# Seven 128-feature up products and a 64-row last down chunk in the second expert layer

### Which function is being tuned?

```python
x = x + ga * _L1_attn_ref(h, ...)
h = _layernorm(x, axis=-1) * (1 + cb) + sb
x = x + gb * _L1_ffn_ref(h, gate_w, w1, w2, w3)

# _L1_ffn_ref
gates = jnp.zeros((T, 8)).at[rows, top_i].set(top_w)
for e in range(8):
    hid = jax.nn.silu(x @ w1[e].T) * (x @ w3[e].T)     # 448 features each
    out = out + hid @ w2[e].T * gates[:, e:e + 1]
```

### Which lines change?

The 448 gate and 448 up features are together cut into seven chunks of 128. The first weight buffer holds 512 columns: gate features 0 to 383, then a mixed chunk with the last 64 up features (partitions 0 to 63 of its product) and the last 64 gate features (partitions 64 to 127). The second holds up features 0 to 383. SiLU becomes two instructions, the second of which reads partitions 64 to 127 of PSUM and writes partitions 0 to 63. The multiplication becomes two as well. The down product has three chunks of 128 rows and one of 64. The down weights are loaded on all 128 partitions (zeros fill the last chunk's unused rows).

```diff
+TAIL = F1 - 3 * 128
+WA, WB = F1 + TAIL, F1 - TAIL
-    w_now = [buf(f"f_w_now{q}_", [P, 2, F // (1 if layer else 2)]) for q in range(2)]
+    w_now = [buf(f"f_w_now{q}_", [P, WA + WB if layer else F]) for q in range(2)]
+    split = WA if layer else F // 2
...
# VectorE: weights and hidden
-            nc.vector.tensor_copy(w_now[s % 2][:, 1, :], w_second(e)).then_inc(w_b, 1)
+            nc.vector.tensor_copy(w_now[s % 2][:, split:], w_second(e)).then_inc(w_b, 1)
...
-                nc.vector.tensor_tensor(hidt[q][0:FC], PS[0:FC, 5 + 2 * q, :].rearrange("p (c n) -> p c n", c=4),
-                                        sil[q][0:FC], ALU.mult).then_inc(hid_ready, 1)
+                nc.vector.tensor_tensor(hidt[q][:, 0:3], PS[:, 5 + 2 * q, 0:WB].rearrange("p (c n) -> p c n", c=3),
+                                        sil[q][:, 0:3], ALU.mult).then_inc(hid_ready, 1)
+                nc.vector.tensor_tensor(hidt[q][0:TAIL, 3], PS[0:TAIL, 4 + 2 * q, WB:], sil[q][0:TAIL, 3], ALU.mult
+                                        ).then_inc(hid_ready, 1)
...
# ScalarE: SiLU and weights
-            nc.scalar.activation(sil[s % 2][0:FC], PS[0:FC, 4 + 2 * (s % 2), :].rearrange("p (c n) -> p c n", c=4), ACT.Silu
+            bank = 4 + 2 * (s % 2)
+            nc.scalar.activation(sil[s % 2][:, 0:3], PS[:, bank, 0:WB].rearrange("p (c n) -> p c n", c=3), ACT.Silu
                                  ).then_inc(sil_ready, 1)
+            nc.scalar.activation(sil[s % 2][0:TAIL, 3], PS[TAIL:, bank, WB:], ACT.Silu).then_inc(sil_ready, 1)
...
-            nc.scalar.copy(w_now[s % 2][:, 0, :], w_first(e)).then_inc(w_a, 1)
+            nc.scalar.copy(w_now[s % 2][:, 0:split], w_first(e)).then_inc(w_a, 1)
...
# TensorE: up and down
-                for c in range(4 if layer else 2):
-                    last = nc.tensor.matmul(PS[0:FC, 4 + 2 * q + n, c * P:(c + 1) * P],
-                                            w_now[q][:, n, c * FC:(c + 1) * FC], hgt[q][:], start=True, stop=True)
+                for c in range((4, 3)[n] if layer else 2):
+                    first = (n * split // P + c) * P
+                    last = nc.tensor.matmul(PS[:, 4 + 2 * q + n, c * P:(c + 1) * P],
+                                            w_now[q][:, first:first + P], hgt[q][:], start=True, stop=True)
...
             for c in range(4):
-                last = nc.tensor.matmul(PS[:, 2 + q, 0:D], hidt[q][0:FC, c, :],
-                                        w_down[0:FC, bass.ds(e, 1), c, :].rearrange("p a d -> p (a d)"),
+                live = slice(0, TAIL if layer and c == 3 else P)
+                last = nc.tensor.matmul(PS[:, 2 + q, 0:D], hidt[q][live, c, :],
+                                        w_down[live, bass.ds(e, 1), c, :].rearrange("p a d -> p (a d)"),
                                         start=(c == 0), stop=(c == 3))
```

More of the change, by code:

```diff
@@ L903, in experts_programs @@
     w_a, w_b = semaphore("f_w_a"), semaphore("f_w_b")
+    HIDS = layer + 1
     sb["y_out"] = [(y_out[q], 16 * ((S - 1 - q) // YR + 1)) for q in range(YR)]
@@ L909, in w_first @@
         w = sb["w_up"][layer][0][:, bass.ds(e, 1), :].rearrange("p a f -> p (a f)")
-        return w if layer else w[:, 0:F // 2]
+        return w if layer else w[:, 0:split]
     def w_second(e):
         w = sb["w_up"][layer][-1][:, bass.ds(e, 1), :].rearrange("p a f -> p (a f)")
-        return w if layer else w[:, F // 2:]
+        return w if layer else w[:, split:]
     def sync(sp):
@@ L926, in sync @@
             for half in range(2):
-                sp.dma_start(sb["w_down"][1][0:F1 // 4, half * (E // 2):(half + 1) * (E // 2)],
+                sp.dma_start(sb["w_down"][1][:, half * (E // 2):(half + 1) * (E // 2)],
                              dram["w2_1"][:, half * (E // 2):(half + 1) * (E // 2)]).then_inc(loaded, 16)
@@ L1029, in hidden @@
             if layer:
-                ve.wait_ge(sil_ready, s + 1)
+                ve.wait_ge(sil_ready, 2 * s + 2)
             if s >= 2:
@@ L1107, in gated @@
             if s >= 2:
-                ac.wait_ge(hid_ready, s - 1)
-            nc.scalar.activation(sil[s % 2][0:FC], PS[0:FC, 4 + 2 * (s % 2), :].rearrange("p (c n) -> p c n", c=4), ACT.Silu
+                ac.wait_ge(hid_ready, HIDS * (s - 1))
+            bank = 4 + 2 * (s % 2)
+            nc.scalar.activation(sil[s % 2][:, 0:3], PS[:, bank, 0:WB].rearrange("p (c n) -> p c n", c=3), ACT.Silu
                                  ).then_inc(sil_ready, 1)
+            nc.scalar.activation(sil[s % 2][0:TAIL, 3], PS[TAIL:, bank, WB:], ACT.Silu).then_inc(sil_ready, 1)
         def weights(s):
@@ L1184, in up @@
             if s >= 2:
-                pe.wait_ge(hid_ready, s - 1)
+                pe.wait_ge(hid_ready, HIDS * (s - 1))
                 if not layer:
@@ L1197, in down @@
             q = s % 2
-            pe.wait_ge(hid_ready, s + 1)
+            pe.wait_ge(hid_ready, HIDS * (s + 1))
             if not layer:
@@ L2072, in now @@
                 return inner.enter_context(nc.sbuf_tensor(name, shape, F32))
-            sb["w_up"][1] = [now(n, [P, E, F1]) for n in ("w1_1", "w3_1")]
+            sb["w_up"][1] = [now("w1_1", [P, E, WA]), now("w3_1", [P, E, WB])]
             sb["w_down"][1] = now("w2_1", [P, E, 4, D])
@@ L2119, in layouts @@
     out["lams"] = np.stack([a[f"L1_attn_lambda_{n}"] for n in ("q1", "q2", "k1", "k2")])[None]
-    out["w1_1"] = a["L1_ffn_w1"].transpose(2, 0, 1)
-    out["w3_1"] = a["L1_ffn_w3"].transpose(2, 0, 1)
-    out["w2_1"] = a["L1_ffn_w2"].transpose(2, 0, 1).reshape(4, F1 // 4, E, D).transpose(1, 2, 0, 3)
+    w1, w3, w2 = (a[f"L1_ffn_w{n}"].transpose(2, 0, 1) for n in (1, 3, 2))
+    out["w1_1"], out["w3_1"] = np.concatenate([w1[:, :, 0:WB], w3[:, :, WB:], w1[:, :, WB:]], axis=2), w3[:, :, 0:WB]
+    out["w2_1"] = np.zeros((4 * P, E, D), np.float32)
+    out["w2_1"][0:F1] = w2
+    out["w2_1"] = out["w2_1"].reshape(4, P, E, D).transpose(1, 2, 0, 3)
     return {k: np.ascontiguousarray(v) for k, v in out.items()}
```

### What does the profiler show before the change?

One profiled execution on the slowest core, in us unless ns is written; L12 is line 12 of the kernel. 1 busy time (PEld: TensorE's weight loads), 2 busy tenths in 40 slices (PEclk: granted clock), 3 DMA queues, 4 the chain that ended last, 5 costly groups with the idle time before them and its releaser, 6 DMA issues. The chain is left out here.

```text
span 623.0 us, 12685 instructions
## 1 busy us (share of the span) xinstructions
PE 510.5 (82%) x3814; PEld 346.7 (56%) x3814; DVE 424.7 (68%) x1653; ACT 334.8 (54%) x559; POOL 310.0 (50%) x472
## 2 busy tenths in 40 slices
PE   4978469935488999999999999999555399999970
PEld 3657369932133344544545444445344399999970
DVE  4884736625666799999999999973546555445536
ACT  5655236614533377777777777777242244444423
POOL 2541055347323386565677568654220367777630
PEclk9998669975666599999999999999955599999995
DMA  9400022222753045657634443322191011111205
GB/s 332 174 2 33 35 48 69 66 71 52 151 87 90 12 109 127 129 108 169 155 102 111 125 122 88 80 45 64 27 341 68 21 45 51 48 47 54 47 27 202
DMA packets 90411, 58.18 MB, mean 93 GB/s; under 512 B 72661, under 2 KB 76758, under 8 KB 88458
## 3 DMA queue, kind: packets, MB, share of 16 engines
q1 hardware_dynamic: 81994, 41.31, 26.3%
q0 software_dynamic: 3744, 7.68, 4.9%
q10 hardware_dynamic: 4608, 8.39, 3.8%
HBM read 37.72 MB, written 19.63 MB: 92 GB/s over the span
## 5 line engine op out<-in xcount | busy, mean ns | idle before, releaser
L1663 DVE CUSTOM_DVE_ANT_1 banks<-banks,a_mask 128x480 f32<-128x480 f32 (+14 forms) x480 | 189.8, 458 | 14.9 <-PE banks L1890 13.0
L1790 ACT ACTIVATE a_prob_<-banks 128x1024 f32<-128x1024 f32 x160 | 155.0, 1022 | 49.1 <-PE banks L1904 49.1
L1526 POOL TENSOR_SCALAR_AFFINE_SELECT a_prob_<-a_prob_ 128x512 f32<-128x512 f32 x128 | 80.8, 635 | 83.9 <-ACT a_prob_ L1790 82.9
L1890 PE MATMUL banks<-a_k_u_,a_q_u_ 72*128 72x512 bf16 (+15 forms) x512 | 108.3, 307 | 3.6 <-DVE a_neg_max_ L1663 2.7
L1890 PEld LDWEIGHTS banks<-a_k_u_,a_q_u_ 72*128 72x128 bf16 x512 | 65.3, 149 | 72.7 <-DVE a_neg_max_ L1663 39.3
L1904 PE MATMUL banks<-a_q_u_,a_k_x_ 75*128 75x512 bf16 x320 | 100.8, 396 | 2.0 <-DVE a_coef_p L1646 1.3
L1191 PE MATMUL banks<-f_hgt,f_w_now 128*112 128x128 f32 (+1 forms) x808 | 101.7, 278 | 0.0
L952 POOL DMA_INDIRECT f_hg<-scratch_h_rows,r_source x62 | 59.8, 964 | 76.5 <-DVE r_source L292 47.5
L1191 PEld LDWEIGHTS banks<-f_hgt,f_w_now 128*112 128x112 f32 (+1 forms) x808 | 96.3, 185 | 0.0
L1916 PE MATMUL banks<-a_prob_,a_v_g_ 128*32 128x512 f32 (+3 forms) x1024 | 84.7, 448 | 0.4 <-POOL a_prob_ L1526 0.4
L1663 DVE DVE_READ_ACCUMULATOR2_ANT a_neg_max_<- 128x1 f32 x512 | 71.8, 142 | 0.0
(11 more groups left out here) (233 smaller groups left out, 648.5 us busy)
## 6 DMA issues: line engine op xcount, KB each, us to landing
a_q_u_<-scratch_q_parts SPq DMA_DIRECT2D x16, 576.0 KB
scratch_o_rows<-a_o_sb_ ACTq DMA_DIRECT2D x28, 256.0 KB, 2.5
w<-in_w SPq DMA_DIRECT2D x2, 2048.0 KB, 10.2
w<-in_w SPq DMA_DIRECT2D x2, 1792.0 KB, 9.8
scratch_q_parts<-a_part_ SPq DMA_DIRECT2D x24, 128.0 KB
a_k_u_<-scratch_k_parts SPq DMA_DIRECT2D x48, 48.0 KB
scratch_h_rows<-r_h SPq DMA_DIRECT2D x8, 256.0 KB, 2.0
f_back<-scratch_back_rows SPq DMA_DIRECT2D x4, 512.0 KB, 5.0
```

The source lines that it names most:

```text
L1526: nc.gpsimd.affine_select(out=block_p, in_=block_p, pattern=[[0, JH], [1, P]], compare_op=ALU.is_ge, fill=0.0, base=0, channel_multiplier= ...
L1663: last = nc.vector.tensor_tensor_reduce(out=found, in0=found, in1=mask[:, :, TG - 4 * (t + 1):], scale=-1.0, scalar=-MASKED, op0=ALU.add, ...
L1790: nc.scalar.activation(prob[g % 2][:, 2 * e:2 * e + 2].rearrange("p s j t c -> p (s j) t c"), PS[:, b0:b0 + 2, :].rearrange("p s (j c t) - ...
L1890: last = nc.tensor.matmul(PS[:, a % 3, off:off + width], queries[:, g % 2, :, t], k_u[r][:, :, g % 2 * TG:g % 2 * TG + 4 * (t + 1)], start ...
```

### How long did it take before?

| | before |
|---|---|
| median of three runs | 625.57 us |
| profiled execution | 624.71 us, span 623.0 us |
| TensorE busy over the span | 510.5 us (82%) |
| VectorE, ScalarE, GpSimd busy | 424.7, 334.8, 310.0 us |
| expert stage of layer 2, 492 to 603 us: TensorE busy | 108.95 of 111.00 us |
| the same stretch: VectorE, ScalarE, GpSimd busy | 54.06, 52.67, 73.03 us |
| TensorE's granted clock in that stretch | 0.98 |

### What was expected?

The prediction took TensorE to bound the 39 tiles of the second layer's experts. It summed 625.57 - 8.6 (saved product) + 0.2 (exposed after the last tile) = 617.2 us, range 615.3 to 620.5 us.

### Faster or slower?

The edit cost 1.1% of the run time.

The kernel became slower, by 1.1%: 631.71 us (median of 9 runs, 629.83 to 632.34) against 624.55 us (median of 10 runs). The ratio is 1.0113, with a 95% interval of 1.0098 to 1.0128. The profiled execution's span grew from 623.0 to 628.6 us (5.6 us); the medians lie 7.2 us apart, and the runs of one kernel spread over up to 2.9 us.

The account below looks back on a forecast made before the run.

Parts of the forecast that it names:

- TensorE bounds the stage: Second layer's experts, 39 tiles: TensorE is busy for all 10.00 us at clock 1.00, so all 8.6 us saved count.
- A tile of 23 records at 0.110 us: Second layer's experts: a tile falls from 2.76 us with 25 records to 2.53 us with 23, one every 0.110 us.
- The wider weights: Remaining products: 128 weight columns for 112 cost nothing, since the first layer's experts run at 0.109 us per record.
- The saved product: Second layer's experts: one product, two records, less per tile saves 0.22 us in each of 39 tiles, 8.6 us together.
- ScalarE, VectorE and GpSimd hide what is added: Expert tiles: copy about 0.08 us longer, SiLU split into 0.46 and 0.27 us, VectorE slack 1.8 us; all hidden.
- After the last tile: End of the second layer's experts: the split SiLU and multiplication are exposed, adding about 0.2 us.
- The way to the other side: 64-row down product: TensorE empties its pipeline going in and out, adding 14 us, about 631 us; slower had chance 0.06.

### Why was the prediction wrong?

The prediction was 617.2 us, faster by 8.4 us; the kernel became slower, 631.71 us against 624.55 us (ratio 1.0113, 1.0098 to 1.0128). The main cause is the down product with 64 rows. TensorE loses 0.34 us in each tile by going from 128 rows to 64 and back, and that is more than the 0.18 us that the saved product gives. With the last chunk on 128 rows, padded with zeros, and all else of the change kept (the padded variant), the kernel took 618.66 us against 623.61 us (ratio 0.9914); with only the last chunk cut to 64 rows in the kernel before, it took 637.64 us (ratio 1.0210).

- **TensorE bounds the stage, and all of the change there lies on the path: right.** From 500 to 600 us it is busy without a gap before and after, at a granted clock of 1.00, and the span moved with the tile. From the third tile to the last, 36 tiles at 2.90 us on average for 2.75 us make about 5.5 us; the profiled spans differ by 628.6 - 623.0 = 5.6 us. The medians differ by 7.2 us; no trace shows what the other executions add to that.
- **A tile of 23 records at 0.110 us, "23 x 0.110 = 2.53 us": this step failed.** It gave the 64-row records the pace of the others. A tile took 2.91 us. Of the 0.38 us that were missed, 0.34 us are the two changes of the row count: the first 64-row load waits until 0.20 us after the last 128-row matmul started, instead of hiding under it, and the next tile's transpose is held back in the same way.
- **The wider weights "should cost nothing": off by a little.** The rest, about 0.04 us, is here: 14 up records with 128 weight columns take 1.56 us from the first of them to the first down product, 0.111 us each, where 16 with 112 columns took 1.75 us, 0.109 us each. The prediction had divided 10 us by the 92 records of a window in the first layer, and that count includes records that only reach into the window. The same count for the second layer was 94, which by the same division gives 0.106 us against the 0.110 us of its tiles; so the two counts beside each other already spoke for a slower pace with 128 columns. The first layer's tiles in the timeline (17 records from 100.09 to 101.99 us) give 0.112 us, and 23 x 0.112 = 2.57 us is the tile that the padded variant showed.
- **The saved product: right in kind, smaller in size.** Predicted were 8.6 us. The padded variant's profiled span fell by 5.6 us: 36 tiles at 2.56 us for 2.75 us give 6.7 us, and about 1 us was lost at the start of the stage. There the 14 up records of its second tile took 2.79 us, since the granted clock was 0.50 (1.2 GHz) from 497.9 to 500.5 us, where the kernel before had 1.00 (2.4 GHz) in the same stretch.
- **ScalarE, VectorE and GpSimd hide what is added: right.** In the kernel after, the copy takes 0.62 us, the SiLU 0.48 and 0.27 us (no row of the prediction shows a small instruction for its 0.27 us, but the estimate came out); the multiplications end 1.5 us before the down product that uses them. After the last tile 0.2 us were to be exposed; in the padded variant the last down products wait 0.24 us for the split multiplication.
- **The way to the other side, a TensorE that empties on the way into and out of 64 rows, was the right mechanism with the wrong chance.** It was priced at 2 x 0.18 = 0.36 us per tile and 631 us; measured are 0.34 us and 631.71 us. That the total came so close is partly luck: the sum it was added to was 1.5 us too low (617.2 us, where the padded variant took 618.66 us), and the price for 39 tiles about 0.8 us too high. It had a chance of 6% for slower. The rows that the prediction rested on held changes between 128 and 112 rows alone, which cost nothing. But the trace of the kernel before held the price elsewhere, near its start, where products on 4 rows stand between products on 128 rows (timeline, cut to short stretches):

```profile
23.19 0.38 PE L751 MATMUL banks<-wkv,h_t 128*128 128x256 f32 x1
23.40 0.38 PE L751 MATMUL banks<-wkv,h_t 128*128 128x256 f32 x1
23.71 0.69 PE L760 MATMUL banks<-gate_c,sel 4*128 4x512 f32 x1
24.25 0.59 PE L760 MATMUL banks<-gate_c,sel 4*128 4x512 f32 x1
24.68 0.59 PE L760 MATMUL banks<-gate_c,sel 4*128 4x512 f32 x1
25.10 0.59 PE L760 MATMUL banks<-gate_c,sel 4*128 4x512 f32 x1
25.62 0.33 PE L738 MATMUL banks<-ident,xn 128*128 128x128 f32 x1
25.79 0.38 PE L738 MATMUL banks<-ident,xn 128*128 128x128 f32 x2
```

The 4-row records are 0.43 us apart among themselves. The first of them comes 0.31 us after a record whose like was 0.21 us ahead of it, the second 0.54 us after the first; the first transpose comes 0.52 us after the last 4-row record and the second 0.17 us later, where 0.11 us is usual. Together that is 0.10 + 0.11 + 0.09 + 0.06 = 0.36 us by times rounded to 0.01 us, close to the 0.34 us of a 64-row product among 128-row ones.

One further question was settled: the cost belongs to the change of the row count and not to each 64-row record. With two down chunks on 64 rows in place of one, the tile stayed at 2.91 us. What the held record waits for shows too: it starts 0.07 us before the recorded end of the last matmul on the other row count, whether that matmul lasts 0.27 us (a 64-row one), 0.38 us (the record at 23.40 us above) or 0.59 us (the one at 25.10 us), so it waits for that matmul to run out, as far as ends that are modelled in the trace can show it. The Trainium skill, page "TensorEngine Tiling (Array Packing)", section "Key Properties", states that changing the tiling mode "drains the TensorE". The trace fits this if a product on 64 rows is taken as another mode than one on 128: 0.20 us on the way in and 0.15 us on the way out, none between two 64-row loads.

### What carries over to other kernels?

In a stretch that TensorE bounds, do not put a lone product on 64 rows among products on 128: an odd last chunk was cheaper padded with zeros to the 128 rows of its neighbours (2.57 us per tile) than run on 64 rows (2.91 us). If products on 64 rows are needed, put them side by side, since only the changes cost here. Before a change brings in a new kind of product, look for its like elsewhere in the trace of the kernel before. Price a saved product by the distance from one record to the next in a steady stretch with the new shape, not by a count of records in a window.

### What was not expected of the hardware?

- The number of rows in use is not what matters by itself: in the kernel before, chunks of 112 rows ran beside transposes and up products on 128 rows without any delay (0.11 us per record); chunks of 64 rows did not. The attention of that kernel, with products in bfloat16 on 75 rows, narrows the border:

```profile
421.15 0.28 PE L1968 MATMUL banks<-a_wproj,a_at_ 128*128 128x128 f32 x1
421.27 0.38 PE L1904 MATMUL banks<-a_q_u_,a_k_x_ 75*128 75x512 bf16 x1
```

The 75-row record follows the 128-row one at the usual distance, so the delay begins between 64 and 75 rows, if the number format makes no difference. Float32 products on 65 to 111 rows were not tried.

- Loads with equal rows do overlap: in the kernel with two down chunks on 64 rows, the 64-row loads at 543.49, 543.60 and 543.71 us each take 0.19 us and follow at 0.11 us, while earlier 64-row matmuls are under way (the one of 543.38 us lasts 0.37 us). The Trainium skill, page "TensorE: Matmul & The Clock Gate", section "The mechanism", says in its list of what overlaps that weight loads overlap with matmuls in flight "only when row_grp differs"; this trace shows otherwise for equal rows, and the measurement decides. (The same section also lets a load run ahead into a background weight buffer, which would fit.)
- A busy share of 100% hid the loss: from 540 to 550 us TensorE shows 10.00 of 10.00 us with the 64-row chunk and with the padded one, both with 23 records per tile, while the window touches 80 records with the first and 92 with the second.
